# Softmax denominators from sums of four score groups, and GpSimdE quantising attention's weight blocks

## The edit

- The sums go one level further: `tile_sum` per group, `two_sum` per two groups, a new `four_sum` per four groups. `den` multiplies two operands for each row half, not four. The buffers `aq` go from 6 to 3, and `even` is new.
- The 47 blocks that are quantised behind attention's units go to GpSimdE, in halves of 512 columns: below the threshold into `low`, above it into the block, and the difference of the two. The 17 blocks of the tail stay on VectorE.
- A feed-forward eviction in a group with index 2 modulo 8 goes to VectorE; absolute sums keep out of groups with index 0 modulo 8; the lower half of the scores is issued one group later, and ScalarE's and VectorE's order of work follows.
- GpSimdE issues the loads of the query and key weights in the order of the units behind which they come, between its blocks.

```diff
 XR = 4
 PR = 3
-AR = 6
+AR = 3
 QR = 4
 SR = 3
 GR = 3
...
 for _g in range(NGR):
     if SLOT[_g] is not None and SLOT[_g][0] == "V":
         ON_ACT.add(SLOT[_g])
-    if SLOT[_g] is not None and SLOT[_g][0] == "F1" and _g % 8 != 1 and (_g < THR_AT[1] or SLOT[_g][3] % 2 == 1):
+    if SLOT[_g] is not None and SLOT[_g][0] == "F1" and _g % 8 not in (1, 2) and (_g < THR_AT[1] or SLOT[_g][3] % 2 == 1):
         ON_ACT.add(SLOT[_g])
 EV_AT = {}
 _n = [0, 0]
...
 for _i in range(2 * NGAM):
     GAM_AT.setdefault((5 * _i) // 8, []).append(_i)
 for _i in range(2 * NGAM):
-    GAM_AT.setdefault(21 + (9 * _i) // 8, []).append(2 * NGAM + _i)
+    _g = 21 + (9 * _i) // 8
+    GAM_AT.setdefault(_g + (_g % 8 == 0), []).append(2 * NGAM + _i)
 NQZ = len(FFN) // 4
 def below_at(g):
+    return block_at(g, 1)
+
+
+def block_at(g, part):
     if g in (THR_AT[0] + 2, THR_AT[0] + 4):
         return (g - THR_AT[0]) // 2 - 1
-    return below_after(SLOT[g - 2]) if g >= 2 else None
-
-
-def below_after(u):
-    if u in F_OF and F_OF[u] % 4 == 1 and F_OF[u] // 4 + 2 < NQZ:
-        return F_OF[u] // 4 + 2
-    return None
-
-
-def above_at(g):
-
-    if g in (THR_AT[0] + 2, THR_AT[0] + 4):
-        return (g - THR_AT[0]) // 2 - 1
-    return above_after(SLOT[g - 2]) if g >= 2 else None
-
-
-def above_after(u):
-    if u in F_OF and F_OF[u] % 4 == 3 and F_OF[u] // 4 + 2 < NQZ:
+    if g < 2 or g % 8 == 0:
+        return None
+    n = block_after(SLOT[g - 2], part)
+    return block_after(SLOT[g - 3], part) if n is None and g % 8 == 1 else n
+
+
+def block_after(u, part):
+    if u in F_OF and F_OF[u] % 4 == part and F_OF[u] // 4 + 2 < NQZ:
         return F_OF[u] // 4 + 2
     return None
...
     if below_at(_g) is not None:
         STAGE.append(("qz", below_at(_g)))
 for _u in TAIL:
-    if below_after(_u) is not None:
-        STAGE.append(("qz", below_after(_u)))
+    if block_after(_u, 1) is not None:
+        STAGE.append(("qz", block_after(_u, 1)))
 assert len(STAGE) == 2 * NGAM + NQZ
+
+NPOOL = min(block_after(u, 1) for u in TAIL if block_after(u, 1) is not None)
+
+BEHIND = [(U_OF[("THR", n // 8)] if n < 4 else max(U_OF[FFN[4 * (n - QR) + 3]], U_OF[("THR", n // 8 % 2)]), "qz", n)
+          for n in range(NPOOL)]
+BEHIND += [(U_OF[("K", hp - 1, TS - 1)], "wk", hp) for hp in range(1, HP)]
+BEHIND += [(U_OF[("Q", hp * TS - 1)], "wq", hp) for hp in range(1, HP)]
+BEHIND.sort()
 assert [g for g in range(NGR + 2) if below_at(g) == 8][0] > THR_AT[1] + 2
...
         e.dma_start(out=wq[:], in_=wqd[0:128, :]).then_inc(d_wq, 16)
         e.wait_ge(v_xh, KC - 4)
         e.dma_start(out=wv[1][:], in_=wvd[128:256, :]).then_inc(d_wv[1], 16)
-        for hp in range(1, HP):
-            e.wait_ge(p_u, U_OF[("K", hp - 1, TS - 1)] + 1)
-            e.dma_start(out=wk[:], in_=wkd[hp * 128:(hp + 1) * 128, :]).then_inc(d_wk, 16)
-            e.wait_ge(p_u, U_OF[("Q", hp * TS - 1)] + 1)
-            e.dma_start(out=wq[:], in_=wqd[hp * 128:(hp + 1) * 128, :]).then_inc(d_wq, 16)
+
+        def quantise(n):
+
+            k = n // 8 % 2
+            e.wait_ge(v_thr, k + 1)
+            e.wait_ge(d_stg[n % SR], 16 * (n // SR + 1))
+            if n >= QR:
+                e.wait_ge(p_u, U_OF[FFN[4 * (n - QR) + 3]] + 1)
+            for i in range(2):
+                if n >= 1 or i == 1:
+                    e.wait_ge(g_qz, 2 * n + i)
+                half = slice(512 * i, 512 * i + 512)
+                e.tensor_single_scalar(out=low[:], in_=stg[n % SR][:, half], scalar=thrn[k][:, 0:1],
+                                       op=ALU.is_lt).then_inc(g_lt, 1)
+                e.tensor_single_scalar(out=wz[n % QR][:, half], in_=stg[n % SR][:, half], scalar=thr[k][:, 0:1],
+                                       op=ALU.is_gt).then_inc(g_lt, 1)
+                e.wait_ge(g_lt, 4 * n + 2 * i + 2)
+                e.tensor_tensor(out=wz[n % QR][:, half], in0=wz[n % QR][:, half], in1=low[:],
+                                op=ALU.subtract).then_inc(g_qz, 1)
+
+        for behind, kind, i in BEHIND:
+            if kind == "qz":
+                quantise(i)
+            elif kind == "wk":
+                e.wait_ge(p_u, U_OF[("K", i - 1, TS - 1)] + 1)
+                e.dma_start(out=wk[:], in_=wkd[i * 128:(i + 1) * 128, :]).then_inc(d_wk, 16)
+            else:
+                e.wait_ge(p_u, U_OF[("Q", i * TS - 1)] + 1)
+                e.dma_start(out=wq[:], in_=wqd[i * 128:(i + 1) * 128, :]).then_inc(d_wq, 16)
         e.wait_ge(v_s, NITP)
         for i, u in enumerate(LASTF2):
...
             rows = slice(64 * r, 64 * r + 64)
             if r == 0:
                 wait_for_bank(u)
-                e.wait_ge(v_f, 4 * itp + 4)
+                e.wait_ge(v_q, 2 * itp + 2)
             else:
                 e.wait_ge(p_hu, UPPER[u] + 1)
-            for k in range(4):
+            for k in range(2):
                 for hh in range(2):
                     mm = e.matmul(bank(BANK[u])[64 * hh:64 * hh + 64, :], ones[rows, :],
-                                  aq[(4 * itp + k) % AR][rows, 512 * hh:512 * hh + 512],
-                                  start=(r == 0 and k == 0), stop=(r == 1 and k == 3), tile_position=(64 * r, 64 * hh))
-                if k == 3:
+                                  aq[(2 * itp + k) % AR][rows, 512 * hh:512 * hh + 512],
+                                  start=(r == 0 and k == 0), stop=(r == 1 and k == 1), tile_position=(64 * r, 64 * hh))
+                if k == 1:
                     mm.then_inc(p_d if r == 1 else p_hu, 1)
-                yield k == 3
+                yield k == 1
         def last_den(k):
-            n = 4 * (NITP - 1) + k
+            n = 2 * (NITP - 1) + k
             if k == 0:
                 e.wait_ge(v_n, NITP)
-                e.wait_ge(v_f, n + 4)
+                e.wait_ge(v_q, n + 2)
             for q in range(4):
                 mm = e.matmul(bank(4)[32 * q:32 * q + 32, :], ones[:, 0:32],
                               aq[n % AR][:, 512 * (q // 2):512 * (q // 2) + 512],
-                              start=(k == 0), stop=(k == 3), tile_position=(0, 32 * q))
-            if k == 3:
+                              start=(k == 0), stop=(k == 1), tile_position=(0, 32 * q))
+            if k == 1:
                 mm.then_inc(p_d, 1)
         def upper(w):
...
                 if SLOT[w] is not None:
                     yield from unit_half(0, SLOT[w])
-        def lower_attention(w):
+        def lower_scores(w):
+
+            if 1 <= w <= NGR:
+                yield from scores(1, w - 1)
+
+        def lower_pv(w):
             if w >= 2:
                 yield from pv(1, w - 2)
-            else:
-                yield False
-                yield False
-            if w < NGR:
-                yield from scores(1, w)
         def lower_ring():
...
         inside = False
         now = 0
         for w in range(NGR + 2):
-            first = 4 if den_at(w) is not None else 0
+            first = 2 if den_at(w) is not None else 0
             if w in THR_AT:
                 ended.append(now)
-            up, low, p = upper(w), lower_attention(w), 0
+            up, low, p = upper(w), lower_scores(w), 0
             while True:
                 end = next(up, None)
-                if end is None and p >= first + 10:
+                if end is None and p >= first + 8:
                     break
                 if end:
                     ended.append(now)
-                if first + 6 <= p < first + 10:
+
+                if p == first + 6:
+                    low = lower_pv(w)
+                if p < 2 or first + 6 <= p < first + 8:
                     next(low, None)
                 elif inside or (taken < len(ended) and now > ended[taken] + 2):
                     inside = not next(ring)
...
                              bias=b1r[:, qi * FCQ + fc:qi * FCQ + fc + 1]).then_inc(a_u, 1)
         for g in range(NGR + 2):
+            if 1 <= g <= NGR:
+                exps(1, g - 1)
+            if g < NGR:
+                exps(0, g)
             if g >= 2 and SLOT[g - 2] in ON_ACT:
                 out_of_psum(SLOT[g - 2])
             if g >= 11 and g % 8 == 3:
                 ln_den(g // 8 - 1)
-            if g < NGR:
-                exps(0, g)
-                exps(1, g)
-            if g >= 11 and g % 8 == 3:
+            if g >= 12 and g % 8 == 4:
                 recip(g // 8 - 1)
         ln_den(NITP - 1)
         recip(NITP - 1)
...
     v_c, v_sg, v_st, v_mv, v_xh = sem("v_c"), sem("v_sg"), sem("v_st"), sem("v_mv"), sem("v_xh")
     v_u, v_n, v_s, v_t = sem("v_u"), sem("v_n"), sem("v_s"), sem("v_t")
-    v_f = sem("v_f")
+    v_f, v_q = sem("v_f"), sem("v_q")
+
+    g_lt, g_qz = sem("g_lt"), sem("g_qz")
     v_gam, v_gs, v_thr, v_lt, v_qz = sem("v_gam"), sem("v_gs"), sem("v_thr"), sem("v_lt"), sem("v_qz")
     v_cb, v_o = sem("v_cb"), sem("v_o")
+
+    def wait_quantised(e, n):
+
+        if n < NPOOL:
+            e.wait_ge(g_qz, 2 * n + 2)
+        else:
```

(67 more changed lines are left out.)

## What the kernel has to compute

```python
xn = layernorm(x)                                  # x: (8, 2048, 1024) float32
q, k, v = heads(xn @ Wq.T), heads(xn @ Wk.T), heads(xn @ Wv.T)     # 16 heads of 64
attn = softmax((q @ k.T) * 64 ** -0.5 * pmask)     # pmask: 1 inside blocks of 8 positions, sigmoid(0.1) elsewhere
s = attn @ v

def quantize(W):                                   # to -1, 0, 1
    gamma = mean(abs(W))
    return clip(round(W / (gamma + 1e-5)), -1, 1)

hidden = relu(xn @ quantize(W1).T + b1)            # 4096 features
g = silu(hidden @ quantize(W2).T + b2)
out = x + s * g
```

## Where the time went without the edit

| | before |
|---|---|
| time, median of 3 runs | 962.15 us (960.65 to 962.84) |
| the profiled execution, its own time | 961.55 us |
| its slowest core's span | 959.6 us (cores 953.5 to 959.6) |
| TensorE busy | 903.5 us, 94% |
| VectorE busy | 709.4 us, 74% |
| ScalarE busy | 660.7 us, 69% |
| GpSimdE busy | 27.3 us, 3% (DMA issues) |
| chain that ended last | TensorE 80%, VectorE 8%, issue 6%, DMA 4% |

### Profiler output for the unedited kernel

One profiled execution on the slowest core, in us unless ns is written; L12 is line 12 of the kernel. 1 busy time (PEld: TensorE's weight loads), 2 busy tenths in 40 slices (PEclk: granted clock), 3 DMA queues, 4 the chain that ended last, 5 costly groups with the idle time before them and its releaser, 6 DMA issues.

```text
span 958.9 us, 34807 instructions; the slowest of 8 cores (953.5 to 959.6 us)
## 1 busy us (share of the span) xinstructions
PE 903.5 (94%) x13684; PEld 569.3 (59%) x13684; DVE 709.4 (74%) x1013; ACT 660.7 (69%) x777; POOL 27.3 (3%) x54
## 2 busy tenths in 40 slices
PE   1998988987899999999999999999999999999997
PEld 1446655665666666666668666666776665444443
DVE  3769988988677878877777787787777787632587
ACT  1668866876687777888887777778888875044332
POOL 0000000000000000000000000000000000100500
PEclk9999999999999999999999999999999999999999
DMA  8589877554111121102011211211111111542784
GB/s 199 156 231 265 268 241 218 200 186 168 35 36 47 46 47 46 47 25 68 25 47 35 58 47 46 47 47 38 33 36 46 47 46 46 154 133 66 208 319 153
DMA packets 30716, 100.85 MB, mean 105 GB/s; under 512 B 3680, under 2 KB 3680, under 8 KB 30304
## 3 DMA queue, kind: packets, MB, share of 16 engines
q1 hardware_dynamic: 20800, 75.56, 24.9%
q0 software_dynamic: 5152, 14.68, 7.3%
q10 hardware_dynamic: 4608, 8.39, 2.3%
HBM read 96.52 MB, written 8.39 MB: 109 GB/s over the span
## 4 chain that ended last, share of the span: by engine, by line
PE 80%; DVE 8%; issue 6%; DMA 4%; ACT 1%; DVEq 0%; SPq 0%; ACTq 0%
PE PS L377 41%; PE PS L368 15%; PE PS L534 10%; PE PS L509 10%; DMA arena<-xP 3%; DVE arena L816 2%; DMA arena<-w1b 2%; PE PS L555 1%; DVE arena L838 1%; PE PS L467 1%; DVE arena L853 1%; ACT arena L682 1%; PE PS L429 1%; DVE arena L756 1%; DVE arena L843 1%
## 5 line engine op out<-in xcount | busy, mean ns | idle before, releaser
L377 PE MATMUL PS<-arena 64*64 64x512 bf16 x8128 | 694.5, 378 | 11.5 <-DVE arena L779 3.0
L682 ACT ACTIVATE arena<-PS 128x1024 bf16<-128x1024 f32 x512 | 518.4, 1023 | 147.4 <-PE PS L509 136.5
L377 PEld LDWEIGHTS PS<-arena 64*64 64x64 bf16 x8128 | 406.2, 107 | 158.8 <-issue 38.9
L509 PE MATMUL PS<-arena 64*64 64x512 bf16 x2048 | 316.4, 379 | 8.4 <-DVE arena L787 4.5
L534 PE MATMUL PS<-arena 64*64 64x512 bf16 x2048 | 315.7, 378 | 5.6 <-DVE arena L843 2.7
L853 DVE TENSOR_TENSOR arena<-arena 128x1024 bf16<-128x1024 bf16 x256 | 175.4, 685 | 51.0 <-ACT arena L682 50.4
L509 PEld LDWEIGHTS PS<-arena 64*64 64x64 bf16 x2048 | 127.2, 107 | 46.7 <-issue 17.3
L534 PEld LDWEIGHTS PS<-arena 64*64 64x64 bf16 x2048 | 127.6, 107 | 44.1 <-issue 13.2
L368 PE MATMUL PS<-arena 128*128 128x512 bf16 x656 | 147.8, 379 | 0.0
L368 PEld LDWEIGHTS PS<-arena 128*128 128x128 bf16 x656 | 64.0, 98 | 77.8 <-issue 0.8
L859 DVE TENSOR_TENSOR arena<-arena 128x1024 bf16<-128x1024 bf16 x128 | 88.6, 692 | 13.4
(11 more groups left out here) (48 smaller groups left out, 358.1 us busy)
## 6 DMA issues: line engine op xcount, KB each, us to landing
arena<-w1b SPq DMA_DIRECT2D x16, 1024.0 KB, 7.6
arena<-w2b SPq DMA_DIRECT2D x16, 1024.0 KB, 6.6
arena<-w1b SPq DMA_DIRECT2D x32, 512.0 KB, 3.7
arena<-w2b SPq DMA_DIRECT2D x32, 512.0 KB, 3.5
arena<-xP SPq DMA_DIRECT2D x16, 512.0 KB, 4.7
arena<-xT POOLq DMA_DIRECT2D x32, 256.0 KB, 8.4
outT<-arena ACTq DMA_DIRECT2D x32, 256.0 KB, 3.1
arena<-wvb POOLq DMA_DIRECT2D x2, 1024.0 KB, 15.7
```

Source lines behind the costliest of these rows:

```text
L377: mm = e.matmul(bank(BANK[u])[64 * m:64 * m + 64, :], stationary[c][rows, 64 * m:64 * m + 64], moving[c][rows, :], start=(r == 0 and c == ...
L509: mm = e.matmul(bank(2 * r + k)[64 * m:64 * m + 64, :], kb[hp % 2][rows, col:col + 64], rhs, start=True, stop=True, tile_position=(64 * r, ...
L682: e.activation(out=pt[g % PR].rearrange("p (k h c) -> p k h c", k=2, h=2)[:, :, r, :], in_=PS[:, 1024 * r:1024 * r + 1024].rearrange("p (k ...
```

## A guess before measuring

TensorE, 99.55 and 98.75 us busy in two 100 us stretches of attention, was taken to set the pace. Sum: 962 - 13.6 - 1.5 + 3 = 950 us, range 941 to 959 us.

## On the chip

Run time went up by 7.1%.

The changed kernel takes 1031.87 us (median, 1028.57 us the lowest) against 962.33 us: 1.0714 times the time before, 95% interval 1.0685 to 1.0744, 70 us slower. In the last group of experiments (the idle additions, and VectorE relieved) cores 4 to 7 of the chip had a granted clock of 0.97 to 0.99 in nearly every execution, those of the kernel before included, so those runs are set against the 972.41 us that the kernel before took there, and small differences are read from cores 0 to 3.

What follows compares the result with a forecast made beforehand.

Steps and rivals of the forecast that it cites:

- 248 x 55 ns = 13.6 us: Denominator step (L555) in attention: 248 of 496 quarter-array matmuls go, some 55 ns each, all on TensorE's path.
- VectorE's load falls by 45 us: VectorE: 44 us of additions and 6 us of evictions gained, 95 us of weight blocks lost.
- up to 3 us at the start: GpSimdE at block 0, wanted right behind the threshold: up to 3 us lost.
- Sixty-four additions of 0.69 us, 44 us: VectorE gets 64 more additions of 0.69 us (as L859), 44 us.
- the weight passes that VectorE loses: VectorE loses 47 of 64 weight blocks, each 1.28 + 0.75 us (L838, L831), 95 us.
- the forecast had eight: About eight evictions move from ScalarE to VectorE at 0.75 us each (as L799), 6 us.
- a block at 4 to 6 us: GpSimdE's weight block, at two to three times VectorE's time: 4 to 6 us; no row prices it.
- it keeps up later: GpSimdE keeps up with its blocks, one due about every 14 us, save perhaps at block 0.
- The rival that was named: GpSimdE's passes and VectorE's additions exclude each other at SBUF, evictions come late: about 975 us; chance of slower overall 0.15.

Runs made afterwards that it cites:

- the idle additions: Kernel before plus 64 additions of 128x1024 on VectorE into a buffer nobody reads: 982.25 us against 972.41 us; 6 us slower on cores 0 to 3.
- VectorE relieved: Four-group sums, the 1.28 us pass left out for 47 attention blocks: 1.0074 of the kernel before in old order, 1.0302 in new order with all blocks on VectorE.

## Looking back

### Why the prediction was wrong

**What was forecast.** TensorE sets the pace; half of the denominators' matmuls go, 248 x 55 ns = 13.6 us, all on TensorE's path; VectorE's load falls by 45 us, so it frees PSUM no later than before; GpSimdE's passes cost up to 3 us at the start; 950 us. Measured: 1032 us, 70 us slower.

**The main cause: the steps that were taken out of TensorE were the time in which VectorE emptied the PSUM bank that TensorE needs next.** The sums of four groups alone made the kernel 28 us slower (991 us against 963), the largest part of the 70, with no GpSimdE pass and in the old order of work. The units beside attention and the denominators go round three banks. Where a denominator is put in, the next two units take over the banks of units that ended shortly before. Counted in the program's order, the first step of the new unit came six of TensorE's steps of 0.215 us behind the last step of the old one, 1.29 us; with the halved denominator it comes four behind, 0.86 us (in the changed kernel's own order, four and six). An eviction takes 0.69 to 0.75 us on VectorE alone, and the hand-over from TensorE and back comes on top. So each denominator saves two steps, 0.43 us, and then TensorE waits up to twice. With nothing changed but the sums and the denominator, the list from 300 to 800 us has 39 waits for VectorE's evictions, 17.6 us, where the kernel before has 12, 3.3 us; TensorE was busy 472.5 us of these 500, and 494.8 before. It is not that VectorE came late: with VectorE relieved of 60 us on top, 16 us below its load before the change, the kernel was still 0.7% slower than before, and there were 41 such waits, 16.8 us, each next to a denominator and each with VectorE idle ahead of the eviction. In one of them VectorE sat idle for 0.96 us until TensorE ended the old unit, and TensorE then waited 0.37 us for it. With six steps TensorE had waited only where VectorE was busy up to the eviction. That the matmuls cost 55 ns each fits the step of four in 0.215 us; that taking them out moves the next start forward was the step that failed. No run changed this distance alone, by a fourth bank or another place of the denominator: the cause is read from where the waits lie.

**The additions were counted as load and not as delay.** Sixty-four additions of 0.69 us, 44 us, were only set against the weight passes that VectorE loses. As idle work in the kernel before they cost 6 us (on cores 0 to 3); which wait they lengthen isn't shown. The sums alone missed the forecast by 42 us (28 us slower for 13.6 faster). Half of that, 21 us, is what relieving VectorE of 60 us gave back; these additions are a part of it, and not all, as the relief goes 16 us beyond them. The other half stayed with VectorE relieved, and the 41 waits put it down to the distance between the uses of a bank.

**The new order of work, taken for neutral, cost some 23 us.** With all blocks on VectorE, sums and order together cost 51 us, the sums alone 28. The order puts ScalarE's evictions behind both exponentials of a step and the lower half's scores, with their exponentials, four of TensorE's steps later; 13 evictions go from ScalarE to VectorE (the forecast had eight), and absolute sums and weight passes change their places. Nearly all of the 23 us lie ahead of the ninth of the 32 denominators, which came at 342 us and not at 319: from 150 to 300 us TensorE was busy 121.7 us at a granted clock of 0.92, against 130.0 us at 0.97 with the sums alone. Putting ScalarE's evictions back ahead of the exponentials moved the waits to VectorE's evictions and left the time at 1016 us; with VectorE relieved the order still cost 2.3%. Its other parts were not tried one by one: which of them does it stays open.

**GpSimdE was priced at half.** I put a block at 4 to 6 us; it takes 9.3. It was right that it keeps up later, and wrong that up to 3 us are lost at the start: with blocks 0 to 3 in its fixed order ahead of the load of the query weights, TensorE waited 16.6 us once for that load, and issuing the load right behind block 0 made the kernel some 13 us faster. In all GpSimdE's passes cost some 19 us beyond the same kernel with all blocks on VectorE (70 us slower than the kernel before, and 51).

**The rival that was named was real and small.** It gave 975 us if VectorE's additions and GpSimdE's passes exclude each other at SBUF. Six passes a block for 37 blocks on data that nobody needs, put into the kernel before, cost some 15 us, with additions at 0.74 and 0.83 us for 0.69. The Trainium skill, "SBUF — State Buffer", section "Who interferes with whom", states that a VectorE instruction with two inputs in SBUF contends with a GpSimdE instruction that reads SBUF, and that one with at most one such input does not, outside VectorE's two-port modes. The trace agrees: additions of two SBUF tensors stretch, an addition with one input in PSUM stays at 0.683 us (0.686 before). The weight pass that compares one SBUF input stretched as well, from 0.747 to 0.844 us; whether it ran in such a mode no run shows. This is also where VectorE's relief went: 47 blocks less are 47 x 2.03 = 95 us, and the forecast had 45 us less in all, yet its busy time rose from 709 to 735 us. The third additions took 61 us, the others grew by 24 + 18 us, the 13 evictions moved from ScalarE came to 10 us; that leaves some 8 us of the rise unexplained.

**How the 70 us divide.** 28 us for the sums in the old order, 23 us more for the new order, 19 us more for GpSimdE. These are steps from one kernel to the next, each against the kernel before of its own group of runs, so they add up to 70 us by construction; in another sequence the shares could differ.

### What to carry to other kernels

Work that is taken out of the engine that sets the pace pays only as far as the next buffer is free by then. Count, at the place where it goes, how much time lies between the last use of the buffer that comes next and its new use, and compare that with the emptying's duration plus its hand-over: here 0.86 us was too short for an eviction of 0.69 to 0.75 us, and 1.29 us was enough unless VectorE came late. In the profile before, 99% busy in that stage, the sign was only 12 short waits at these places, 3.3 us of 500: they say that there was little slack, not how much the change would cost. And an engine that issues loads and computes in one fixed order should have the loads ahead of the work that isn't needed yet.

### What the runs showed of the hardware

- GpSimdE's compare of 128x512 from float32 to bfloat16 took 1.56 us at its shortest in the changed kernel, more than twice the 0.75 us that VectorE needs for 1024 columns; its bfloat16 subtraction took 1.15 us, the shorter of the two, though it reads two tensors. The Trainium skill, "GPSIMD Engine Reference", section "Engine selection", states that work with two inputs is about twice as slow there and work with one input runs roughly at line rate; for this compare the trace differs.
- In the kernel with the sums of four groups, the new order and all blocks on VectorE, TensorE stood still for 1.9 us at one place and came back at a granted clock of 0.56 for 3.7 us, where it had been 1.00. By these figures the stop cost roughly twice its length: 1.9 us, and some 1.6 us (3.7 x 0.44) in which nothing was gained, an estimate.
